# Text norm in the tree's table, tree indices spread by reads from DRAM, two operator pieces on 128 rows

## The chip, the cores and the metric

The kernel runs on one core of a Trainium2 chip. A core has five engines with their own instruction streams, which wait for one another by semaphores: PE (matmul, with PEld for the loads of its weights), DVE (VectorE), ACT (ScalarE), POOL (GpSimd) and SP (SyncE, which here only issues DMAs). The metric is the device time of one execution in microseconds; lower is better.

## The reference

64 images and 64 texts become 133 tokens each of width 64: 5 from an image (a convolution by windows and a gelu), 128 from a table of 2048 text structures. A table row is the root of a binary tree with 8 leaves:

```
h = _layer_norm(comp_emb[leaf_ids], gamma, beta)
off = 0
while h.shape[1] > 1:
    n = h.shape[1] // 2
    ops = op_emb[op_ids[:, off:off + n]]
    cat = jnp.concatenate([ops, h[:, 0::2], h[:, 1::2]], axis=-1)
    h = _layer_norm(jnp.einsum('nkc,cd->nkd', cat, W_bin) + b_bin, gamma, beta)
    off += n
root = h[:, 0]
out = root[struct_indices]
```

(structures 0 and 1 give zeros). Then one transformer layer follows on all 64 x 133 tokens, in float32: `h = h + attention(_layernorm(h))`, with 8 heads of width 8, whose scores mix `q.k`, `(q.k)**2` and `(qr(q).qr(k))**2` by a 1x1 convolution ahead of the softmax, and `h = h + ffn(_layernorm(h))`, with a shared expert and 8 others, the top 2 of them by a router.

`qr(q)` is the orthonormal basis of the 133x8 matrix of one head. The kernel gets it from the 8x8 Gram matrix and the top 8 rows (the 5 image tokens and the first 3 text tokens).

## The kernel before, in words

Two texts make a pair, and there are 32 pairs (`PAIRS`). Bound to one core, the program has these stages, each written once per engine:

- **Tree** (`tree` on PE, ACT, DVE and POOL; slots 0 to `TS + 1` = 9). A slot takes 2 x 128 structures (`u` = 0, 1) through level 0 (8 nodes), the slot before through level 1 (4 nodes, half of these structures' second level) and the one before that through level 2 (the root). Leaf and operator vectors are picked by matmuls with one-hot matrices, in three bf16 pieces of a table that sum to float32: `level0` makes for each node 3 operator matmuls (L1342, 64 rows) and 12 leaf matmuls (L1355); `upper` makes 3 operator matmuls and one float32 product with the turned children (L1382). `turn` (L1369) transposes the children into bank 5, from where ACT copies them (L946, L953). The level's norm is ACT's square and square root (L932, L937), DVE's sum, reciprocal and product (L1197, L1202, L1205), and POOL's gain and offset (L783, L786).
- **One-hots.** The one-hots (`hots`, L1137 to L1141 on DVE) need a structure's indices on all 128 partitions. `pick_ids` (L1128, DVE) masks one of 16 rows, `spread` (L1322, PE) multiplies it with ones into banks 0 to 3, and `copy_ids` (L913, ACT) copies the result.
- **Roots.** SP stores the roots of a slot in `root_dram` (L700). When all are stored, POOL gathers them: 64 indirect DMAs (L807), one for each text, 128 rows each, straight into `h_txt`. Four semaphores count 16 texts each.
- **Tokeniser.** PE L1413 and L1418, ACT's gelu, DVE's copies; then `weights`, which lays out the layer's weights on DVE.
- **Norm and pairs.** `norm1(0)` is the layernorm of the image tokens (10 partitions), `norm1(1)` to `norm1(4)` that of 16 gathered texts each. Between them run the pairs (`first`, 8 at a time): ACT stages the normed rows, PE transposes them (L1440, L1441), DVE copies them to `hs`, ACT copies these to `hn_t`, PE makes q and k of the text rows (L1447) and of the 5 image rows (L1448), DVE adds the biases (L1268, L1270), PE makes the Gram matrices (L1456: 8 matmuls, half from each kind of row), and DVE masks and reduces them into `gall` (L1276, L1282). Ahead of each group of 8 pairs PE makes 10 or 6 matmuls 128x512 whose result is not used (`keep_warm`, L1463).
- **Factorisation.** PE lays `gall` and the top rows beside each other (L1488, L1492), `factorise` on DVE makes a Cholesky factor in 8 pivots (L415, L422, L424) and the signs. Meanwhile POOL adds the projection's bias to `h_txt` and `h_tok` (L825, L826) and makes the first pair's keys (L835, L841).
- **Attention** of the 32 pairs, the router, the experts. They hold the span from about 380 us on.

Each engine runs its instructions in the order in which they are written. A float32 matmul is issued as two instructions, each with its own weight load (where a row counts matmuls, it counts these).

## Time and profile before

| | us |
|---|---|
| median of 3 runs | 1441.99 |
| lowest, highest | 1433.79, 1442.0 |
| profiled execution (its span) | 1433.96 (1432.2) |

| stretch, us | what runs | bound |
|---|---|---|
| 0 to 27 | loads, tables, first one-hots | DMA, then a chain of DVE, ACT, PE |
| 27 to 156 | tree, 10 slots | PE |
| 156 to 171 | tokeniser | PE |
| 171 to 199 | weights, layernorm of the image tokens | DVE |
| 199 to 321 | pairs with the four norms of the texts | PE and DVE in turn |
| 321 to 380 | factorisation | DVE |
| 380 to 1432 | attention, router, experts | PE |

The page gives the busy time of each engine, the same in 40 slices with the clock that PE was granted, and the chain of work that ended last. The trace under it answers for a stretch (busy time, clock, DMA share), for a line, or with the instructions in order of time; a merged row there gives its start, the time it covers, and a count.

### The profile page before, as it was taken

To read this page: it belongs to the slowest core of one execution; us is meant where nothing else is said; L and a number is where in the kernel's file an instruction comes from. 1 tells how busy PE (TensorE), PEld (TensorE's weight loads), DVE (VectorE), ACT (ScalarE), POOL (GpSimd) and SP (SyncE) were. 2 spreads that over 40 slices of the span, in tenths; PEclk is the share of its full clock that TensorE was granted. 3 is DMA by queue.
4 is the path that set the end of the run, shared out by engine and by line. 5 is a ranking of instruction groups with operands and counts; after the bars stand their busy time and mean duration, and the time that the engine had idled before them with its cause. 6 is when DMAs were issued, how large, how long until landed. Compare 5 with 4: busy or idle time off the path is not lost.

```text
span 1432.2 us, 40302 instructions
## 1 busy us (share of the span) xinstructions
PE 1268.0 (89%) x14839; PEld 939.1 (66%) x14839; DVE 983.7 (69%) x2271; ACT 745.2 (52%) x1661; POOL 644.8 (45%) x705
## 2 busy tenths in 40 slices
PE   4999749991499999999999999999718999999998
PEld 2777525551367767777777777777517888888887
DVE  5553278787477877778777787778765666666665
ACT  2443222220266666666666666666325666666665
POOL 1232577005268778877788777887300000000000
PEclk9955869995699999999999999999859999999999
DMA  8300011000000000000000000000003333333332
GB/s 101 58 6 4 19 23 24 1 4 2 2 6 6 6 3 4 4 4 4 2 4 4 4 2 4 4 2 0 1 26 110 102 123 101 98 110 118 98 98 69
DMA packets 51712, 48.64 MB, mean 34 GB/s; under 512 B 40624, under 2 KB 46512, under 8 KB 47568
## 3 DMA queue, kind: packets, MB, share of 16 engines
q1 hardware_dynamic: 49616, 45.89, 12.1%
q0 software_dynamic: 2048, 2.10, 0.8%
q8 instruction: 31, 0.51, 0.1%
q14 instruction: 17, 0.14, 0.0%
HBM read 42.81 MB, written 2.98 MB: 32 GB/s over the span
## 4 chain that ended last, share of the span: by engine, by line
PE 80%; DVE 13%; ACT 4%; issue 2%; DMA 1%; POOL 0%; SPq 0%; DVEq 0%; ACTq 0%; POOLq 0%
PE bank L1676 11%; PE bank L1694 11%; PE bank L1544 9%; PE bank L1518 9%; PE bank L1576 5%; PE bank L1532 4%; PE bank L1355 3%; DVE arena L464 3%; PE bank L1559 3%; PE bank L1456 2%; ACT arena L1029 2%; PE bank L1342 1%; PE bank L1322 1%; PE bank L1447 1%; PE bank L1448 1%
## 5 line engine op out<-in xcount | busy, mean ns | idle before, releaser
L1107 ACT ACTIVATE arena<-bank,b_col 128x266 f32<-128x266 f32 x576 | 233.0, 483 | 144.7 <-PE bank L1676 144.6
L595 DVE TENSOR_TENSOR arena<-arena 128x532 f32<-128x532 f32 x256 | 179.2, 710 | 121.8 <-ACT arena L1107 109.4
L1029 ACT ACTIVATE arena<-bank 128x798 f32<-128x798 f32 x192 | 160.6, 837 | 93.2 <-PE bank L1518 92.0
L1518 PE MATMUL bank<-arena 64*128 64x133 f32 x2304 | 180.0, 288 | 10.8 <-ACT arena L1029 10.2
L1676 PE MATMUL bank<-arena,w_both 64*128 64x133 f32 x2304 | 176.3, 291 | 0.9 <-DVE arena L583 0.9
L903 POOL COPY arena<-hn_t 128x133 f32 (+1 forms) x32 | 9.6, 302 | 353.9 <-PE bank L1676 349.8
L1518 PEld LDWEIGHTS bank<-arena 64*128 64x128 f32 x2304 | 145.9, 187 | 33.0 <-ACT arena L1029 15.1
L1694 PE MATMUL bank<-arena,w_s 128*64 128x133 f32 x2304 | 165.3, 283 | 0.0
L1676 PEld LDWEIGHTS bank<-arena,w_both 64*128 64x128 f32 x2304 | 145.0, 189 | 24.4 <-ACT arena L1107 11.7
L464 DVE TENSOR_SCALAR arena<-bank,score_c 128x798 f32<-128x798 f32 (+2 forms) x128 | 103.7, 830 | 75.8 <-PE bank L1544 75.7
L1544 PE MATMUL bank<-arena,mix 64*64 64x399 f32 x1536 | 150.9, 507 | 0.0
L1694 PEld LDWEIGHTS bank<-arena,w_s 128*64 128x64 f32 x2304 | 128.8, 137 | 16.3 <-ACT arena L1107 0.2
L835 POOL TENSOR_TENSOR arena<-arena,head_of 128x2304 f32<-128x2304 f32 x32 | 133.1, 4158 | 6.9 <-ACT arena L1008 6.9
L872 POOL TENSOR_TENSOR arena<-arena 128x399 f32<-128x399 f32 x64 | 66.3, 1035 | 124.9 <-ACT arena L1052 124.9
L502 DVE TENSOR_REDUCE arena<-arena 128x266 f32<-128x1596 f32 x32 | 98.5, 3079 | 1.1
L1532 PE MATMUL bank<-arena 64*128 64x133 f32 x1152 | 88.2, 285 | 3.7 <-DVE arena L464 1.1
L485 DVE TENSOR_TENSOR arena<-arena,bank 128x1197 f32<-128x1197 f32 x64 | 86.5, 1395 | 0.7 <-PE bank L1596 0.7
L1532 PEld LDWEIGHTS bank<-arena 64*128 64x128 f32 x1152 | 73.4, 188 | 14.5 <-DVE arena L464 12.5
L1544 PEld LDWEIGHTS bank<-arena,mix 64*64 64x64 f32 x1536 | 49.3, 132 | 46.7 <-issue 35.3
L1052 ACT ACTIVATE arena<-arena 128x1197 f32<-128x1197 f32 x64 | 76.5, 1195 | 4.9 <-DVE arena L485 4.8
L1034 ACT ACTIVATE arena<-bank 128x384 f32<-128x384 f32 x96 | 43.4, 489 | 62.9 <-PE bank L1559 62.9
L807 POOL DMA_INDIRECT h_txt<-root_table,arena x64 | 65.7, 1026 | 21.2 <-issue 19.2
(329 smaller groups left out, 2339.5 us busy)
## 6 DMA issues: line engine op xcount, KB each, us to landing
arena<-gate_table SPq DMA_DIRECT2D x32, 1064.0 KB
arena<-hn_t SPq DMA_DIRECT2D x32, 66.5 KB, 1.8
out_dram<-arena SPq DMA_DIRECT2D x64, 32.0 KB
arena<-in_x_dram SPq DMA_DIRECT2D x1, 1344.0 KB, 15.9
arena<-in_x_dram SPq DMA_DIRECT2D x1, 1328.0 KB, 18.5
w_both<-in_L_ffn_W1p_dram SPq DMA_DIRECT2D x2, 512.0 KB
h_txt<-root_table,arena POOLq DMA_INDIRECT x64, 2.4
out_dram<-arena SPq DMA_DIRECT2D x64, 1.2 KB
```

What stands on the lines that cost most here:

```text
L464: ins = nc.vector.tensor_scalar(ll[u][:, :, RUN * j + lo:RUN * j + lo + n, :].rearrange("p b t n -> p b (t n)"), psum[:, 2:4, lo * N:(lo + ...
L485: nc.vector.tensor_tensor(ll[p1][:, b, 0:TILES], ll[p1][:, b, 0:TILES], bank[7][:, b * N:b * N + N].unsqueeze(1).to_broadcast([P, TILES, N ...
L502: nc.vector.tensor_reduce(ll[u][:, :, TILES, :], ll[u][:, :, 0:2 * RUN, :].rearrange("p b t n -> p b n t"), AX.X, ALU.max).then_inc(ev("to ...
L595: nc.vector.tensor_tensor(h, h, gates[par][:, e].unsqueeze(1).to_broadcast([P, 2, 2, N]), ALU.mult).then_inc(ev("weighted"), 1)
L835: nc.gpsimd.tensor_tensor(kbd[par], kk[par].unsqueeze(2).to_broadcast(shape), head_of[:, :].unsqueeze(1).unsqueeze(3).to_broadcast(shape), ...
L1029: nc.scalar.activation(sq[i % 2][(u + i // 2) % 2], psum[:, 0:2, 0:W], ACT.Square).then_inc(ev("sq_done"), 1)
L1107: nc.scalar.activation(hg[e][:, c].rearrange("p (b n) -> p b n", b=2), psum[:, 2 * (e % 3):2 * (e % 3) + 2, c * N:c * N + N], ACT.Gelu, bi ...
L1518: ins = mm(bank[half.start // D][:, x * N:x * N + N], kbd[u][half].rearrange("p s h k -> p (s h k)")[:, lo:lo + P], q[u][half, b, :], star ...
L1532: mm(bank[2 + b][:, x * N:x * N + N], linb[u][half].rearrange("p s o k -> p (s o k)")[:, lo:lo + P], qq[u][half, b, :], start=x == 0, stop ...
L1544: ins = mm(bank[2 + b][other if b else half, 0:W], mix[half, x, :], sq[b][(u + j) % 2][half, x, :], start=False, stop=k == 1)
L1676: ins = mm(bank[2 * (e % 3) + b][:, c * N:c * N + N], w1_both[half, e, c * P:c * P + P], x_s[u][half, :], start=True, stop=True)
L1694: ins = mm(bank[6][b * D:b * D + D, 0:N], w2_s[:, e, c, :], hg[e][:, c, b * N:b * N + N], start=False, stop=e == EXPERTS and c == 1)
```

## The change

- **Text norm in the table.** `root_dram` gets two rows of 64 for each structure: the layernorm of the root and the root with the projection's bias. DVE makes the norm in the tree's slots, one slot later than the root (`root_moments` with `bn_stats` and `bn_aggr`, `root_norm`; ACT one square root), POOL the other one. A slot (10) is added. The gathers bring both into `token_rows` (512 bytes for each row), and ACT copies the second half to `h_txt` (`copy_roots`, L990 after). `norm1` is left only for the image tokens.
- **Pairs.** PE makes `hn_t` from the gathered rows by matmuls with the identity, two for a pair; ACT copies from PSUM to `hn_t`. q and k and the Gram matrices are made of the text rows alone. The image tokens are turned once, ahead of the pairs (64 small matmuls, L1445 after), and their share of the Gram matrices is made on DVE (`gtok`, nine 128x512 products and sums), and added in `factorise`. The groups are of 10, 10, 8 and 4 pairs. `keep_warm` is gone.
- **Indices.** ACT stores the casted indices in `ids_dram`, waits, and issues in each slot two DMAs that read one row of it into all 128 partitions (`load_ids`). `pick_ids`, `spread` and `copy_ids` are gone.
- **Operator pieces.** Two of the three operator pieces lie below each other on 128 rows, and the one-hot compares with an index that counts 0 to 63 twice (`iota_op`): 2 matmuls instead of 3.
- **POOL.** The add to `h_txt` is gone, that to `h_tok` stands before the last 8 gathers.
- Semaphores that are used once are merged into one for each engine (`once`).

```diff
-            def copy_ids(s, u):
-                act.wait_ge(ev("ids_bc"), 2 * s + u + 1)
+            def load_ids(s, u):
                 need(act, ev("hot"), 2 * s + u - 1)
-                for i, (lo, hi) in enumerate(ID_PARTS):
-                    ins = nc.scalar.activation(ids_bc[u][:, lo:hi], bank[i][:, 0:hi - lo], ACT.Identity)
-                ins.then_inc(ev("ids_copied"), 1)
+                nc.scalar.dma_start(ids_bc[u], ids_dram[bass.ds(2 * s + u, 1), :].rearrange("a c -> (a c)").partition_broadcast(P)
+                                    ).then_inc(ev(f"ids_loaded{u}"), 16)
...
+            def root_moments(s):
+
+                dve.wait_ge(ev("roots_raw"), s + 2)
+                nc.vector.tensor_reduce(mark[:, 0:1], eps_col[:, :], AX.X, ALU.max)
+                for u in range(2):
+                    ins = nc.vector.bn_stats(root_st[:, u, :], root_raw[:, u, :])
+                ins.then_inc(ev("root_stats"), 1)
+                dve.wait_ge(ev("root_stats"), s + 1)
+                nc.vector.tensor_reduce(mark[:, 1:2], eps_col[:, :], AX.X, ALU.max)
+                for u in range(2):
+                    ins = nc.vector.bn_aggr(root_mv[:, u, :], root_st[:, u, :])
+                ins.then_inc(ev("root_moments"), 1)
+
+            def root_norm(s):
+                dve.wait_ge(ev("root_std"), s + 1)
+                nc.vector.reciprocal(root_inv, root_std).then_inc(ev("root_inv"), 1)
+                dve.wait_ge(ev("root_inv"), s + 1)
+                need(dve, ev("roots_stored"), 16 * s)
+                for u in range(2):
+                    ins = nc.vector.tensor_scalar(root_rows[:, u, 0, :], root_raw[:, u, :], root_mv[:, u, 0:1],
+                                                  root_inv[:, u:u + 1], ALU.subtract, ALU.mult)
+                ins.then_inc(ev("roots_normed"), 1)
...
             def first(s, u):
                 p1 = 1 - u
                 if within(s, 0, PAIRS):
-                    pe.wait_ge(ev("staged"), s + 1)
-                    need(pe, ev("hs_ready"), s - 1)
-                    pe.transpose(bank[u][:, 0:TXT], st_txt[u].rearrange("p a b -> p (a b)"), ident[:, :])
-                    pe.transpose(bank[u][:, TXT:TXT + 2 * TOK], st_tok[u].rearrange("p a b -> p (a b)"),
-                                 ident[0:2 * TOK, 0:2 * TOK]).then_inc(ev("hs_mm"), 1)
+                    need(pe, ev("hn_t_ready"), s - 1)
+                    for b in range(2):
+                        ins = mm(bank[u][b * D:b * D + D, 0:TXT], token_rows[:, 2 * s + b, 0, :], ident[:, :],
+                                 start=True, stop=True)
+                    ins.then_inc(ev("hs_mm"), 1)
```

In the loop of the tree ACT stands like this before (row by row what it issues and waits for; L913 is `copy_ids`, L946 and L953 the copies of the turned levels, L932 and L937 square and root of level 0):

```order
L913 ACTIVATE arena<-bank 128x512 [waits hot]
L913 ACTIVATE arena<-bank 128x512
L913 ACTIVATE arena<-bank 128x448 x2
L944 REGISTER_ALU
L52 REGISTER_ALU [waits kids0]
L946 ACTIVATE arena<-bank 128x512 [waits level1]
```

and after (L913 is `load_ids` now, L950 and L957 the copies, L936 the square):

```order
L913 DMA arena<-id_table 128x1920
L948 REGISTER_ALU
L52 REGISTER_ALU [waits kids0]
L950 ACTIVATE arena<-bank 128x512 [waits level1]
L52 ISA
L913 ISA [waits hot]
L913 DMA arena<-id_table 128x1920
L52 REGISTER_ALU [waits kids1]
L957 ACTIVATE arena<-bank 128x256 [waits level2]
L936 ACTIVATE arena<-bank 128x512 [waits var0,level0]
```

Eight copies of a slot have become two DMAs; the second still waits for `hot`, ahead of the copy L957 and of level 0's square.

On DVE the loop of the tree after begins with `root_moments` (L1207 to L1214), ahead of `hots` (L1137):

```order
L1207 TENSOR_REDUCE mark<-eps_col 128x1 [waits roots_raw]
L1209 BN_STATS arena<-arena 128x6 x2
L1211 REGISTER_ALU
L1212 TENSOR_REDUCE mark<-eps_col 128x1 [waits root_stats]
L1214 BN_AGGR arena<-arena 128x2 x2
L1132 ISA
L1137 TENSOR_SCALAR arena<-arena,iota_col 128x1024 [waits level2,half0,ids_loaded0]
```

and before with `hots` itself (then `pick_ids`, L1128):

```order
L52 REGISTER_ALU [waits half0,ids_copied]
L1137 TENSOR_SCALAR arena<-arena,iota_col 128x1024 [waits level2]
L1137 TENSOR_SCALAR arena<-arena,iota_col 128x1024
L1139 TENSOR_SCALAR arena<-arena,iota_col 64x512
L1141 ISA
L1141 TENSOR_SCALAR arena<-arena,iota_col 128x384
L52 ISA
L1128 ISA [waits ids_bc]
L1128 TENSOR_SCALAR arena<-arena,ident 16x1920
```

So `hots` now stands behind a wait for POOL's `roots_raw`.

A pair on DVE before (L1260, L1262 the copies to `hs`, L1268, L1270 the biases):

```order
L1260 COPY arena<-bank 128x128 [waits hn_t_ready,qk_mm,hs_mm]
L1262 COPY arena<-bank 64x5 x2
L1268 TENSOR_TENSOR arena<-bank,b_qk_rows 128x256 [waits gram_mm,qk_mm]
L1270 TENSOR_TENSOR arena<-bank,b_qk_rows 5x256
L1276 TENSOR_TENSOR arena<-bank,head_of 128x128 [waits gram_mm]
```

and after, behind the work on the image tokens that stands ahead of the pairs:

```order
L1281 TENSOR_TENSOR arena<-bank,b_top 128x320 [waits pe_once]
L1287 TENSOR_TENSOR arena<-arena 128x512 [waits dve_chain] x2
L1290 TENSOR_TENSOR arena<-arena 128x512 [waits dve_chain]
L1287 TENSOR_TENSOR arena<-arena 128x512 [waits dve_chain]
L1290 TENSOR_TENSOR arena<-arena 128x512 [waits dve_chain]
L1287 TENSOR_TENSOR arena<-arena 128x512 [waits dve_chain]
L1290 TENSOR_TENSOR arena<-arena 128x512 [waits dve_chain]
L1287 TENSOR_TENSOR arena<-arena 128x512 [waits dve_chain]
L1290 TENSOR_TENSOR arena<-arena 128x512 [waits dve_chain]
L1297 TENSOR_TENSOR arena<-bank,b_qk_rows 128x256 [waits qk_mm,dve_chain]
```

Three of the operations of a pair are gone, and nine wide ones stand once ahead of all pairs.

## Rows read from the trace of the kernel before

**Rows 1.** Busy time by stretch: us, PE, PEld, DVE, ACT, POOL, clock, DMA, GB/s.

```profile
97.44:114.43 16.99, 16.99 (x165) 12.38 (x165) 8.17 (x19) 6.94 (x17) 4.45 (x7) 0.50 0.02 4
...
142.30:156.07 13.77, 7.24 (x49) 6.27 (x48) 3.89 (x13) 3.38 (x10) 6.26 (x10) 0.66 0.05 11
...
206.80:320.65 113.85, 110.95 (x767) 57.35 (x765) 89.81 (x275) 27.27 (x99) 31.45 (x43) 1.00 0.05 11
...
320.65:344.00 23.35, 6.62 (x56) 6.05 (x56) 17.76 (x12) 2.13 (x8) 21.20 (x4) 0.50 0.01 4
...
380.00:1432.00 1052.00, 991.67 (x12539) 763.31 (x12538) 747.06 (x1656) 648.90 (x1403) 512.75 (x539) 0.97 0.12 38
```

**Rows 2.** Timeline of PE in the tree: start us, us, operation.

```profile
27.28 1.75 PE L1322 MATMUL bank<-arena,ones 16*128 16x512 bf16 x4 [5.95 <-issue]
...
61.67 0.98 PE L1322 MATMUL bank<-arena,ones 16*128 16x512 bf16 x4
...
97.44 1.78 PE L1322 MATMUL bank<-arena,ones 16*128 16x512 bf16 x4
...
100.44 0.82 PE L1355 MATMUL bank<-arena 128*128 128x64 bf16 x12
...
101.47 0.82 PE L1355 MATMUL bank<-arena 128*128 128x64 bf16 x12
...
103.13 1.10 PE L1369 MATMUL bank<-ident,arena 128*128 128x128 f32 x4
```

**Rows 3.** Groups by line and shape, 206 to 322 us: busy, mean ns | idle.

```profile
L1463 PE MATMUL bank<-w_both,ident 128*128 128x512 f32 x64 | 28.4, 597 | 0.0
...
L1282 DVE TENSOR_REDUCE arena<-arena 64x128 f32 x56 | 21.1, 376 | 4.2
...
L1268 DVE TENSOR_TENSOR arena<-bank,b_qk_rows 128x256 f32<-128x256 f32 x32 | 13.6, 425 | 3.6 <-PE bank L1448 2.8
...
L1276 DVE TENSOR_TENSOR arena<-bank,head_of 128x128 f32<-128x128 f32 x32 | 9.3, 292 | 3.7 <-PE bank L1456 1.6
```

**Rows 4.** The gathers' line: duration ns min/median/max, first and last start, landing.

```profile
L807 POOL DMA_INDIRECT h_txt<-root_table,arena x64: 943/947/2902, 160.6 to 244.6; - x64
...
DMA to landing us min/median/max: 2.3/2.4/4.3
```

**Rows 5.** Issues of DMAs: count, KB each, us to landing.

```profile
arena<-in_x_dram SPq DMA_DIRECT2D x1, 1344.0 KB, 15.9
```

**Rows 6.** Timeline of ACT and DVE in a slot of the tree.

```profile
87.35 0.60 ACT L946 ACTIVATE arena<-bank 128x512 f32<-128x512 f32 x1 [3.05 <-PE bank L1369]
...
93.70 0.60 ACT L932 ACTIVATE arena<-bank 128x512 f32<-128x512 f32 x1 [2.49 <-PE bank L1355]
...
99.15 1.43 DVE L1137 TENSOR_SCALAR arena<-arena,iota_col 128x1024 bf16<-128x1024 bf16 x2
...
100.92 0.53 DVE L1141 TENSOR_SCALAR arena<-arena,iota_col 128x384 bf16 x1
```

**Rows 7.** Timeline of DVE: memsets and layernorm of the tokens.

```profile
185.62 0.91 DVE L1288 MEMSET arena<- 128x1024 f32 x1 [0.16 <-issue]
...
186.99 2.22 DVE L1243 TENSOR_REDUCE arena<-h_tok 10x32 f32<-10x2048 f32 x1
...
196.75 2.28 DVE L1251 TENSOR_TENSOR arena<-arena 10x2048 f32<-10x2048 f32 x1
```

**Rows 8.** Timeline of PE behind the pairs.

```profile
321.68 3.68 PE L1488 MATMUL bank<-ident,arena 128*128 128x64 f32 x16
...
325.29 1.98 PE L1492 MATMUL bank<-wqk_top,arena 128*64 128x64 f32 x32
```

**Rows 9.** Timeline of the factorisation, DVE and POOL.

```profile
330.90 10.03 DVE L422 TENSOR_TENSOR arena<-arena 128x952 f32<-128x952 f32 x1
...
339.19 3.78 POOL L841 TENSOR_TENSOR arena<-arena,lin_a 128x1152 f32<-128x1152 f32 x1
...
345.00 1.61 DVE L422 TENSOR_TENSOR arena<-arena 128x816 f32<-128x816 f32 x1
```

More of the change, by code:

```diff
@@ L786, in affine @@
                 nc.gpsimd.tensor_tensor(lv_g[level], lv_g[level], beta_bc.unsqueeze(1).to_broadcast(shape),
[L787 removed]
+                                        ALU.add).then_inc(ev(f"leveled{level}" if level < 2 else "roots_raw"), 1)
             def tree(s, _):
@@ L958, in tree @@
                         root(level, s - level)
-            slots(act, 0, 3, TS - 1, TS + 2, 1, tree)
-            act.wait_ge(ev("tok_mm"), 1)
+                if within(s - 3, 0, TS):
+                    act.wait_ge(ev("root_moments"), s - 2)
+                    need(act, ev("root_inv"), s - 3)
+                    nc.scalar.activation(root_std, root_mv[:, :, 1], ACT.Sqrt, bias=eps_col[:, :]).then_inc(ev("root_std"), 1)
+            slots(act, 0, 3, TS - 2, TS + 3, 1, tree)
+            act.wait_ge(*once("tok_mm"))
@@ L988, in _, with copy_roots @@
-            for g in range(4):
-                norm1(g + 1)
-                act.wait_ge(ev("hn_ready"), g + 2)
-                slots(act, 8 * g, max(8 * g, 4), 8 * g + 8, PAIRS + 1 if g == 3 else 8 * g + 8, 2, first)
+                    act.wait_ge(ev("hs_mm"), s + 1)
+                    nc.scalar.activation(hn_t[:, bass.ds(s, 1), 0:TXT], bank[u][:, 0:TXT].unsqueeze(1),
+                                         ACT.Identity).then_inc(ev("hn_t_ready"), 1)
+            def copy_roots(g, lo, hi):
+                act.wait_ge(ev(f"gathered{g}"), 32 * (hi - lo))
+                nc.scalar.activation(h_txt[:, 2 * lo:2 * hi, :], token_rows[:, 2 * lo:2 * hi, 1, :], ACT.Identity).then_inc(
+                    ev("h_copied"), 1)
@@ L994, in copy_q @@
+            for g, (lo, hi) in enumerate(GROUPS):
+                slots(act, lo, max(lo, 2), hi, hi, 2, first)
+                if hi < PAIRS:
+                    copy_roots(g, lo, hi)
             def copy_q(t, par):
@@ new lines, in _ @@
+            ins.then_inc(once("tok_in")[0], 1)
+            nc.vector.memset(gall, 0.0)
+            ch.step(nc.vector.memset(top, 0.0))
+            dve.wait_ge(*once("tok_in"))
+            for b in range(2):
+                half = slice(b * D, b * D + D)
+                ins = nc.vector.tensor_copy(top[half, 0:TOK, b, :], hn_t[half, :, TXT:N].rearrange("p t n -> p n t"))
+            ins.then_inc(once("top_tok")[0], 1)
+            dve.wait_ge(*once("ytok_mm"))
+            ch.step(nc.vector.tensor_tensor(
+                ytok, bank[5][:, 0:TOK * D].rearrange("p (t h c) -> p h t c", t=TOK, h=H),
+                b_top[:, :].rearrange("p (h c) -> p h c", h=H).unsqueeze(2).to_broadcast([P, H, TOK, HD]), ALU.add))
@@ L1254, in first @@
+            shape = [P, H, HD, HD]
+            outer = yt[:, 0:H * HD * HD].rearrange("p (h r c) -> p h r c", h=H, r=HD)
+            for t in range(TOK):
+                ch.step(nc.vector.tensor_tensor(outer if t else gtok, ytok[:, :, t, :].unsqueeze(3).to_broadcast(shape),
+                                                ytok[:, :, t, :].unsqueeze(2).to_broadcast(shape), ALU.mult))
+                if t:
+                    ch.step(nc.vector.tensor_tensor(gtok, gtok, outer, ALU.add))
             def first(s, u):
@@ L1285, in first @@
                     ins.then_inc(ev("gall_ready"), 1)
-            nc.vector.memset(gall, 0.0)
-            nc.vector.memset(top, 0.0)
-            norm1(0)
-            for g in range(4):
-                norm1(g + 1)
-                slots(dve, 8 * g, max(8 * g, 4), 8 * g + 8, PAIRS + 2 if g == 3 else 8 * g + 8, 2, first)
+            for lo, hi in GROUPS:
+                slots(dve, lo, max(lo, 4), hi, PAIRS + 2 if hi == PAIRS else hi, 2, first)
             dve.wait_ge(ev("hn_t_ready"), PAIRS)
```

453 lines of the change are left out of this document (216 added, 237 removed).

## The prediction

> **What bounds the kernel now.** I read the times first: the profiled execution took 1433.96 us (span 1432.2), 8.0 below the median of the three runs, 1441.99. The sum below is made against the profiled one. Then the busy time by stretch, to see which stages the diff touches. From 380 us on nothing changes but the names of semaphores; those 1052 us [rows 1] I leave alone. Everything is decided in the first 380, in four stages.
>
> The tree, slots 0 to 9. Slot 0 starts with the spread at 27.28 [rows 2] and the last two slots run 142.30 to 156.07. The slot from 97.44 to 114.43 is PE for all of its 16.99 us at a granted clock of 0.50 [rows 1]. In it, the spread's four matmuls take 1.71, a group of 3 operator and 12 leaf matmuls takes 1.03 (100.44 to 101.47), so 0.068 each, the turn of level 0 1.0 to 1.1 [rows 2]. The clock column is to be read with care: it prints 1.00 from the start, but the spread at 27.28 takes 1.75 us like that at 97.44, while that at 61.67 takes 0.98 [rows 2]. So the tree ran at the lower level (1.2 GHz) for most of its time.
>
> The stage behind it has PE on the tokeniser, then DVE on layernorm, then 32 pairs until 320.65, at 1.00 and PE 110.95 of 113.85 us busy [rows 1]. The pairs wait for each other, for four norms over gathered rows and for `keep_warm` (28.4 us from 206 us on) [rows 3]. The gathers are not the bound: they start at 160.6 and the last is issued at 244.6, one per 1.3 us [rows 4].
>
> Last, the factorisation, which is DVE with PE idle.
>
> **The change, part by part.** *Start of the tree.* The two picks and the spread ahead of level 0 go (level 0 started at 29.0, behind the spread). In their place ACT stores the indices, waits for the store, and loads them 128 times over. A load of x issued beside these takes 15.9 us to land [rows 5], so the 491 KB loads share busy DMA engines; an estimate from those 1344 KB in 15.9 us, with half the rate for the ids, is 3 to 11 us for the first two loads. `hots(0, 0)` is ahead of the table's split on DVE, so a late load delays that too. I take level 0 from 27.5, a gain of 1.5 (range: 4 gained to 6 lost).
>
> *Slots at the lower clock.* Two spreads go (3.4), and 8 + 6 of the three-piece groups lose one matmul of 0.068 (1.0): 16.99 - 4.4 = 12.6. The spread used to cover the copy of the turned level 0 on ACT, which the turn of level 1 waits for: bank 5 is shared. That copy is 0.60 on ACT [rows 6] and about 0.9 with its handovers, and now stands bare: 13.5. Beside this runs a loop of ACT and DVE. From the square at 93.70 to the end of `hots` at 101.45 are 7.75 us [rows 6]; behind it stand now, on DVE, `root_norm` (three small operations, 0.8), the wait for POOL's affine that `root_norm` itself holds back (1.0), `root_moments` (1.0) and the other `hots` (1.35); then ACT, whose id load waits for that `hots`, can copy and square again (0.6). That is 12.5 from slot 3 on, whatever PE's clock is. So a rise of the clock gives little, and I take 13.0 for slots 3 to 7, 7.7 for slot 0 (8 groups of 0.96), 12.5 and 12.3 for slots 1 and 2: 97.5 in all, to 125.0 instead of 142.30. The tail of 13.77 [rows 1] loses 0.3: PE is free at 138.5 instead of 156.07, **17.6 gained**.
>
> *From there to the end of the pairs.* Call PE free T. Before, the last layernorm operation of the tokens ended at 199.03, T + 43.0, with two memsets of 1.4 in between [rows 7]. After, tokeniser, layernorm and weights are the same work in another order: T + 41.5. PE then turns the tokens, 64 matmuls, 128 passes. The nearest rows are passes with 64 weight columns in alternating halves, 32 in 1.98 us (0.062), and with 128 columns, 16 in 3.68 (0.23) [rows 8]: 7.9 by the first, half of the second per pass gives 14.7. The shape is that of the first, I take 7.9. DVE copies (0.7), clears (1.4), copies `top` (0.6); PE multiplies (1.3); DVE adds the bias (0.5) and makes nine 128x512 products and sums. For these the bounds are 2.28 us per 2048 elements [rows 7], 0.57 each, and 1.61 per 816 [rows 9], 1.0 each: 5 to 9, I take 7. DVE can take pairs from T + 61.
>
> A pair costs DVE the bias add (0.425), the mask (0.292) and two reductions (0.376 each) [rows 3], with gaps 1.6 us. The copies to `hs`, the 5-row add and half of the gram passes are gone, and the four norms, so PE's part is about 1.6 to 1.7 too. 32 pairs give 51.2, the last two slots and ACT's copies of the raw roots 3.5: the pairs end at T + 115.7. **Gathers**: root norm and the wider store put their start at T + 7.4 (before T + 4.5). 64 of 1.25 with the stalls seen before (160.6 to 245.9 for all) are 85, the add to `h_tok` that now stands before the last eight costs 4.6 (uncovered: POOL waits for nothing else), landing 2.4 [rows 4]: T + 99, and the last four pairs with their drain T + 110. That is below 115.7, so the gathers stay hidden by about 6. The pairs end at 254.2 instead of 320.65: of the 66.4 gained, 17.6 are the tree's and **48.8 this stage's**.
>
> *Factorisation.* DVE's first product takes 10.03 us, while the next, six sevenths of its size, takes 1.61 [rows 9]: POOL's tensor work lay on it (one of its four is at 339.19 [rows 9]). Two of these four, the bias adds to `h_txt` and `h_tok`, are now gone or done earlier. The two that make keys are left, and would end about 10.5 us behind the last pair, some 12 us earlier than before. Then DVE has its first pivot's product, subtraction and scaling still to do; that stage ends at 15 us instead of 23.35 [rows 1]: **8.0 gained** (5 to 11). The Trainium skill (GPSIMD Engine Reference, section 1, Specifications) says that GpSimd's SBUF interfaces are shared with VectorE, in contention with DVE operations of two SBUF inputs. These rows agree; by the same rule the nine new products would slow the gathers beside them, and the 6 us of slack would go.
>
> *At nothing:* the merged semaphores, `bp_all` one load earlier on SP (0.4 us at the start), ACT's copies to `h_txt` (ACT is idle for most of the pairs; if it were not, 1.2 each), and the bias folded into the root rows on POOL.
>
> Sum: 17.6 + 48.8 + 8.0 = 74.4; 1434.0 - 74.4 = 1359.6. Two of three runs of before lie 8 above the profiled one, so I say **1361**.
>
> **The rivals.** *A, the pairs stay at the lower clock.* `keep_warm` is deleted, and PE has waited for DVE before the pairs. For it: in 320.65 to 344.00, PE busy 6.62 of 23.35, the clock is 0.50 [rows 1]. Against it: PE would be busy nearly without gaps in the pairs, as at 1.00 before. Price: PE's pair of 1.65 becomes 2.1 (if weights overlap as in the 0.062 row) to 3.3 (all doubled); 34 slots give 15 to 56 more: 1376 to 1417, middle 1385. 16%. The Trainium skill (TensorE: Matmul & The Clock Gate, "Loop structure matters more than you think") says that the loop nest decides whether matmuls stay warm; by it this rival is the case if the pairs come with waits in them.
>
> *B, the gathers are the bound after all:* rows of 512 bytes and DVE work beside them make one gather 1.55 instead of 1.33. Then T + 115.7 becomes about T + 125: 1370. Against it: POOL's 0.947 is the same for almost all 64 [rows 4], whatever DVE did. 10%.
>
> *C, the tree goes faster:* the clock rises often, and the roots' chain hides: 10.5 per slot, 15 less, 1345. For it: the spread at 61.67 shows the higher level inside the tree [rows 2], and PE's part of a slot would be near 8 there. 10%.
>
> *D, the other side: the tree is paced by its id loads.* Each of two buffers needs load, `hots` and an issue on ACT in one slot. It decides from a slot of 13.0 + 74.4 / 8 = 22.3 us, that is a load of 20 us or more; at 30 it gives 1434 + 80 = 1514. Against it: 15.9 us were needed for 1344 KB in a crowd [rows 5], and in the slot at 97.44 the DMA engines are 0.02 busy [rows 1]. 2%.
>
> *E, nothing moves* because DVE's loop and the gathers take all: 1%. My forecast: 61%.
>
> **How the numbers follow.** Low end: C with 5 more from the rest, 1338. High end: A's middle and the bounds of the turned tokens (+7), 1392. That leaves out A's upper half, D and E. The likeliest case's own range is 1348 to 1373. Faster by over 1% (below 1427.6) are all but D, E and nothing of A: 0.96; within 1% 0.02; slower 0.02. One per cent is about what a measurement of this kernel can tell from no change.
>
> **What would show it.** After: slots of the tree 12 to 14 us apart, no slot below 11; DVE's first bias add of the pairs at about 200 (T + 61); pairs 1.6 apart on DVE, clock 1.00; the last gather issued before the last pair begins; DVE's first 952-element product below 4 us. Slots over 15 or `hots` waiting for a DMA landing would make the tree's part wrong; a clock of 0.50 through the pairs, or DVE waiting for PE there, the second part.

## The result, and the profile after

| | before | after |
|---|---|---|
| median, us | 1441.99 (1433.79 to 1445.13, 4 runs) | 1345.96 (1343.13 to 1346.36, 4 runs) |
| span of the profiled execution, us | 1432.2 | 1344.4 |
| mean granted clock | 0.924 | 0.926 |

After over before: 0.9335, 95% interval 0.930 to 0.937. The gain is 96 us by the medians and 87.8 by the two profiled spans; the trace of before lies 8 us under its median, that of after does not lie under its own. The stages below are compared by the traces.

The stages of after, as busy time by stretch (us, then PE, PE's weight loads, DVE, ACT, POOL, each with its count; granted clock; DMA share; GB/s). The first eight are slots 0 to 7 of the tree, the ninth is its tail, then: to DVE's first pair; the pairs; the first pivot; the rest of the factorisation; attention; experts. In slot 0 the clock column prints 1.00 as it did before [rows 2], although its first groups run at the lower level (they start 0.74 us apart, see below).

```profile
28.73:37.27 8.54, 4.67 (x112) 4.58 (x113) 4.18 (x11) 0.90 (x2) 0.00 (x0) 1.00 1.24 240
37.27:45.69 8.42, 6.79 (x133) 6.43 (x133) 5.82 (x12) 1.77 (x4) 2.31 (x3) 0.80 0.78 211
45.69:56.69 11.00, 7.93 (x142) 7.48 (x143) 6.74 (x15) 2.56 (x6) 3.66 (x5) 0.84 0.94 230
56.69:69.06 12.37, 7.58 (x142) 7.08 (x143) 7.67 (x24) 2.91 (x8) 4.94 (x8) 0.86 0.33 88
69.06:81.23 12.17, 7.92 (x142) 7.47 (x143) 8.15 (x27) 3.10 (x9) 4.90 (x7) 0.86 0.27 93
81.23:94.06 12.83, 9.53 (x144) 9.15 (x145) 8.14 (x27) 3.39 (x10) 5.35 (x8) 0.69 0.26 87
94.06:105.25 11.19, 8.70 (x144) 8.37 (x143) 7.69 (x26) 3.12 (x9) 4.25 (x7) 0.75 0.20 56
105.25:114.82 9.57, 8.06 (x142) 7.38 (x142) 6.11 (x22) 3.21 (x9) 4.89 (x7) 0.82 0.06 16
114.82:128.47 13.65, 7.35 (x41) 6.21 (x42) 6.58 (x31) 3.75 (x12) 7.01 (x12) 0.57 0.07 20
128.47:189.96 61.49, 34.26 (x294) 25.65 (x294) 31.16 (x82) 7.38 (x13) 43.49 (x45) 0.67 0.18 47
189.96:241.65 51.69, 41.75 (x433) 23.65 (x433) 44.51 (x129) 11.33 (x32) 28.84 (x38) 0.93 0.13 36
241.65:254.16 12.51, 5.70 (x36) 5.16 (x36) 7.40 (x11) 2.76 (x9) 6.36 (x2) 0.50 0.02 6
254.16:288.82 34.66, 2.13 (x9) 1.74 (x10) 27.45 (x78) 1.50 (x7) 0.14 (x1) 0.50 0.00 0
288.82:980.50 691.68, 639.85 (x7646) 468.35 (x7646) 526.07 (x1177) 416.19 (x828) 504.76 (x512) 0.96 0.01 3
980.50:1344.40 363.90, 353.32 (x4896) 296.14 (x4896) 222.69 (x480) 232.93 (x576) 9.08 (x30) 0.98 0.34 104
```

Beside [rows 1]: the slot was 16.99 us at a clock of 0.50 with PE busy for all of it; now it is 8.4 to 12.8 at 0.69 to 0.86 (slots 1 to 7), with PE idle for a sixth to two fifths of it. PE is free of the tree at 128.47 instead of 156.07: **27.6 gained**. From there to the end of the pairs it takes 113.2 instead of 164.6: **51.4**. The first pivot ends 12.51 behind the pairs instead of 23.35: **10.8**. Behind it 2.0 are lost: attention takes 2.2 more (691.68 against 689.51), the rest 0.2 less. What costs the 2.2 is not known. Together 87.8.

What a group of level 0 is now (timeline of PE: start, the time covered, operation):

```profile
28.73 0.29 PE L1353 MATMUL bank<-arena 128*128 128x64 bf16 x2 [6.70 <-DVE arena L1181]
28.83 0.83 PE L1366 MATMUL bank<-arena 128*128 128x64 bf16 x12
29.47 0.29 PE L1353 MATMUL bank<-arena 128*128 128x64 bf16 x2
...
32.01 0.22 PE L1353 MATMUL bank<-arena 128*128 128x64 bf16 x2
32.07 0.51 PE L1366 MATMUL bank<-arena 128*128 128x64 bf16 x12
32.42 0.22 PE L1353 MATMUL bank<-arena 128*128 128x64 bf16 x2
```

A group is 0.74 us from start to start (28.73 to 29.47) at the lower level (1.2 GHz) and 0.41 at the higher (2.4 GHz). Before it was 1.03 at the lower [rows 2]. One matmul of fifteen went, and 28% of the time. The prediction did not have this: it took off a fifteenth.

ACT in the slot of 12.17 us (start, time, operation; in brackets the idle time before it and who ended it):

```profile
66.22 0.60 ACT L936 ACTIVATE arena<-bank 128x512 f32<-128x512 f32 x1 [1.59 <-PE bank L1366]
...
73.82 0.34 ACTq L913 DMA_DIRECT2D arena<-id_table  x1
74.36 0.60 ACT L950 ACTIVATE arena<-bank 128x512 f32<-128x512 f32 x1 [3.40 <-DVE arena L1140]
77.64 0.34 ACTq L913 DMA_DIRECT2D arena<-id_table  x1
78.11 0.39 ACT L957 ACTIVATE arena<-bank 128x256 f32<-128x256 f32 x1 [3.16 <-DVE arena L1140]
78.39 0.59 ACT L936 ACTIVATE arena<-bank 128x512 f32<-128x512 f32 x1
```

PE has turned level 0 by 72.5 (its four transposes start at 71.86), but ACT's copy (L950) stands behind an id load that waits for the one-hots, and starts at 74.36. From square to square (66.22 to 78.39) it is 12.17: the loop of the prediction (12.5) is there.

### The profile page after: what moved, and what is told of

The parts are those of the page before. It is cut to its first block, busy times and chain, and to the rows that moved or that the text cites. A ratio compares the mean times of both kernels' runs of the same rounds, so it can differ in the third digit from the quotient of the medians.

```text
span 1344.4 us, 39193 instructions
## 1 busy us (share of the span) xinstructions
PE 1148.6 (85%) x14463; PEld 887.1 (66%) x14463; DVE 932.7 (69%) x2190; ACT 698.9 (52%) x1537; POOL 635.4 (47%) x711
## 3 DMA queue, kind: packets, MB, share of 16 engines
q1 hardware_dynamic: 49616, 46.41, 12.8%
## 4 chain that ended last, share of the span: by engine, by line
PE 70%; DVE 17%; ACT 4%; issue 3%; DMA 2%; POOL 1%; DVEq 0%; SPq 0%; ACTq 0%; POOLq 0%
PE bank L1687 12%; PE bank L1705 11%; PE bank L1529 9%; PE bank L1555 9%; PE bank L1587 5%; PE bank L1543 4%; DVE arena L465 4%; PE bank L1570 2%; ACT arena L1033 2%; DMA arena<-id_table 1%; PE bank L1420 1%; PE bank L1366 1%; PE bank L1616 1%; PE bank L1612 1%; PE bank L1702 1%
## 5 line engine op out<-in xcount | busy, mean ns | idle before, releaser
L1529 PE MATMUL bank<-arena 64*128 64x133 f32 x2304 | 180.7, 289 | 10.8 <-ACT arena L1033 10.3
L813 POOL DMA_INDIRECT arena<-root_table,arena x64 | 64.6, 1010 | 21.8 <-issue 19.1
```

Source lines behind the costliest of these rows:

```text
L1529: ins = mm(bank[half.start // D][:, x * N:x * N + N], kbd[u][half].rearrange("p s h k -> p (s h k)")[:, lo:lo + P], q[u][half, b, :], star ...
```

## The experiments

Twelve kernels, each against the kernel before on the same chip. The span is that of the profiled execution (after: 1344.4; before: 1432.2).

| kernel | edit | median, us | span |
|---|---|---|---|
| `e1_ops64` | after, operator pieces three on 64 rows | 1364.03 | 1364.8 |
| `e11_three128` | after, three pieces on 128 rows | 1345.01 | 1342.1 |
| `e12_before128` | before, three pieces on 128 rows | 1401.49 | 1399.2 |
| `e10_before_ids` | before, indices from DRAM | 1423.92 | 1426.3 |
| `e2_spread16` | after, extra matmuls of 16 rows in the tree | 1350.76 | 1349.2 |
| `e3_spread128` | the same on 128 rows | 1348.24 | 1346.1 |
| `e4_loads` | after, id loads behind ACT's copies | 1334.33 | 1331.9 |
| `e5_tree` | e4, PE and DVE reordered in the slot | 1336.16 | 1333.5 |
| `e6_early` | after, tokens turned earlier | 1340.26 | 1338.3 |
| `e7_warm` | e6 and PE kept busy | 1339.85 | 1335.7 |
| `e8_pool` | after, more POOL work in the factorisation | 1352.04 | 1351.1 |
| `e9_best` | e4, e7, POOL's add behind the gathers | 1328.36 | 1325.6 |

The runs of one variant lie within 6 us of each other, but those of the kernel before spread from 1424 to 1460 over all rounds (its median was 1442 to 1445 in each), so the ratios to before are uncertain by 0.5 to 0.9%. The variants ran in other rounds than after itself. So differences of 5 us between variants are read with the traces, and each kernel has one trace.

**Operator pieces: rows or count?** My prediction gave a matmul that goes 0.068 us. Undone in after:

```diff
-                for x in range(2):
-                    mm(o, hot, tab_op[:, x, :], start=x == 0, stop=False)
+                for x in range(3):
+                    mm(o, hot, tab_op[0:rows, x, :], start=x == 0, stop=False)
...
-                    op_terms(o, op_hot[:, u, k * P:k * P + P])
+                    op_terms(o, op_hot[:, u, k * P:k * P + P], OPS)
```

> The changed kernel with one part undone: the operator table in three pieces on 64 rows again, so 14 more matmuls per slot of the tree, 8 of them on 64 rows with the one-hot of 64 rows. In the changed kernel the tree's slots were 8.5, 8.4, 11.0, 12.4, 12.2, 12.7, 11.3 and 10.3 us, at granted clocks of 1.00 to 0.69. Theory 1 (matmuls that use few rows of the array keep the clock at the lower level): the granted clock in the slots falls to 0.5 to 0.6, the first slots become 12 to 13 us instead of 8.5, and the whole is 8 to 15 us longer. Theory 2 (the clock has nothing to do with the rows; PE's work only grows by 14 x 0.034 us at the higher level): 0.5 per slot in the first three and less behind them, where the loop of ACT, DVE and POOL sets the pace: 1 to 3 us longer, clock as before.

Measured: ratio to before 0.9427 (0.936 to 0.949) instead of 0.9335, 18 us more by the medians, 20.4 by the spans. Both theories fell short of that (8 to 15, and 1 to 3).

PE's timeline of `e1_ops64`, a group of level 0 and one of an upper level (whose operator matmuls use 128 rows in every version):

```profile
61.56 0.82 PE L1365 MATMUL bank<-arena 128*128 128x64 bf16 x12
62.32 0.34 PE L1352 MATMUL bank<-arena 64*128 64x64 bf16 x3
62.59 0.82 PE L1365 MATMUL bank<-arena 128*128 128x64 bf16 x12
63.23 0.35 PE L1352 MATMUL bank<-arena 128*128 128x64 bf16 x3
63.38 0.67 PE L1392 MATMUL bank<-arena 128*128 128x64 f32 x2
```

Three operator matmuls with 64 rows take 0.27 to the next start, three with 128 rows 0.15; and twelve leaf matmuls take 0.76 to the next start where 64-row ones follow (61.56 to 62.32), but 0.64 where 128-row ones follow (62.59 to 63.23), as in after (28.83 to 29.47). So going from 128 rows to 64 costs 0.12, and going back 0.12 again: 0.24 per group. The kernel with as many matmuls but no such change:

```diff
-        tab_op = one([2, D], BF16)
+        tab_op = one([3, D], BF16)
...
-                for x in range(2):
+                for x in range(3):
                     mm(o, hot, tab_op[:, x, :], start=x == 0, stop=False)
```

> The changed kernel with three operator pieces again, but all of them on 128 rows (the upper 64 of the table and of the one-hot are zero): as many matmuls as in the kernel with 64-row pieces, without a change of the row count inside a group. In that kernel (1364.0 us against 1346.0) a group of 3 operator and 12 leaf matmuls took 1.03 us at the lower level and 0.65 at the higher; in the changed kernel the group of 2 and 12 takes 0.75 and 0.41. Theory 1 (what costs is going from 64 to 128 rows and back inside each group, 0.2 us, and the slots that grow by it): a group takes 0.80 and 0.44, slots of 8.5 to 12.5, the whole 0 to 4 us over the changed kernel. Theory 2 (it is the number of matmuls): groups near 1.0 and 0.65 and the whole 15 to 20 us over it, as with 64 rows.

Measured: 1345.01, as after; its groups start 0.80 apart at the lower level and 0.44 at the higher, as theory 1 had it. One matmul more per group is worth nothing in the time; the row count is worth 18 us. And the same edit in the kernel before, with everything else left:

```diff
-        op_hot = one([2, 4 * P], BF16, OPS)
+        op_hot = one([2, 4 * P], BF16)
-                    op_terms(o, op_hot[:, u, k * P:k * P + P], OPS)
+                    op_terms(o, op_hot[:, u, k * P:k * P + P], P)
```

> The kernel before with one thing changed: its three operator matmuls for level 0 go over 128 rows instead of 64 (upper half zero). Spreads, picks, count of matmuls and everything behind the tree stay. Theory 1 (the row count's change costs 0.2 us per group, 8 groups in a slot): PE is the bound of the tree there, so 1.6 to 1.8 us per slot and 13 to 15 us in all faster, more if the clock rises with it (up to 40). Theory 2 (nothing in the row count; my prediction gave this part 0.068 us per matmul that goes, and here none goes): no difference within 4 us.

Measured: 1401.49, 0.9756 of before (0.966 to 0.985), so faster, with the size open between 1.5 and 3.4%: 33.0 us less by the spans, 41 by the medians of its round. By the traces all of it is in the tree, which PE leaves at 122.40 instead of 156.07. Windows from one square of level 0 to the next in `e12_before128`:

```profile
65.69:77.19 11.50, 10.13 (x167) 8.13 (x166) 8.74 (x20) 6.66 (x17) 4.78 (x6) 0.85 0.03 6
77.19:87.08 9.89, 8.55 (x167) 6.91 (x166) 7.97 (x19) 6.50 (x17) 4.79 (x6) 1.00 0.03 7
87.08:96.97 9.89, 8.61 (x167) 6.89 (x166) 6.93 (x18) 6.50 (x18) 4.78 (x6) 1.00 0.03 7
```

9.89 us instead of 16.99 with the same 167 or so matmuls. At the lower level the row changes account for 8 x 0.24 = 1.9 of the 7.1; the other 5.2 go with the clock, which stays at the higher level in these two slots (0.85 in the one above them). The Trainium skill (TensorEngine Tiling (Array Packing), "Key Properties") says that a change of the tiling mode drains TensorE; by that rule, if 64 rows count as another mode, the 64-row matmuls between 128-row ones would pay twice per group, and the rows of `e1_ops64` agree, with 0.12 us each.

**What lowers the clock?** The spread's matmuls use 16 rows. As work alone, twice in a slot:

```diff
+            def extra():
+                for i in range(4):
+                    mm(bank[i][:, 0:480], flat[0:16, 0:P], flat[0:16, 0:480], start=True, stop=True)
```

> The changed kernel with the PE work of the spread put back as work alone: twice in a slot of the tree four matmuls of 16 rows x 480 columns in bf16 into banks that nothing reads, with no wait. Before the change these took 0.98 us at the higher level and 1.75 at the lower, so 2 to 3.5 us per slot, 15 in all. Theory 1 (few rows lower the clock): the granted clock goes to 0.5 in the tree, PE is the bound in every slot, slots of 15 to 16.5 us as before the change, 30 to 40 us longer. Theory 2 (only the time counts): PE has 6.5 + 2 us of work in a slot of 12.2 that the loop sets, so slots 3 to 7 stay and the first grow by 2: 4 to 8 us longer. Theory 3 (the more PE is busy, the lower the clock, whatever the rows): as theory 1 here, and the same in the kernel with 128 rows.

> As the kernel with the extra matmuls of 16 rows, but on all 128 rows: the same count, columns and type, the same place, results unused. Theory 1 (few rows lower the clock): clock as in the changed kernel (0.7 to 1.0) or higher, 3 to 8 us longer at most, far from the 16-row kernel. Theory 2 (only the time counts): the same 4 to 8. Theory 3 (a busy PE is given the lower level whatever the rows): 30 to 40 us longer, as with 16 rows.

Measured: 1350.76 and 1348.24, so 4.8 and 2.3 over after: the first is in the 4 to 8 of the theory that only the time counts, the second below it. Neither lowers the clock. From the first square of level 0 to the last its mean is 0.85 in `e2_spread16` and 0.93 in `e3_spread128`, against 0.81 in after (one slot of each, first `e2_spread16`):

```profile
82.36:94.24 11.88, 9.38 (x156) 7.70 (x155) 7.86 (x26) 3.00 (x11) 4.88 (x7) 0.91 0.30 94
```

```profile
79.14:91.02 11.88, 9.16 (x165) 7.59 (x164) 7.87 (x26) 2.99 (x10) 4.74 (x7) 1.00 0.32 94
```

So few rows as such (theory 1) and a busy PE as such (theory 3) are both out; `e12_before128` keeps the spreads of 16 rows and runs at 1.00, and in the pairs before PE was busy for 110.95 of 113.85 us at 1.00 [rows 1]. The remaining part, indices from DRAM without the new operator matmuls:

```diff
-                for i, (lo, hi) in enumerate(ID_PARTS):
-                    ins = nc.scalar.activation(ids_bc[u][:, lo:hi], bank[i][:, 0:hi - lo], ACT.Identity)
+                nc.scalar.dma_start(ids_bc[u], ids_dram[bass.ds(2 * s + u, 1), :].rearrange("a c -> (a c)").partition_broadcast(P)
+                                    ).then_inc(ev(f"ids_loaded{u}"), 16)
```

> The kernel before with one part of the change alone: the indices by reads from DRAM, without picks, spreads and ACT's copies of them; operator matmuls still three on 64 rows, no norm at the roots. My prediction's account of the tree gives for this part: spreads 3.4 us per slot gone, no roots' loop, PE at the lower level 13.5 per slot, so 8 slots from 27.5 to 131 instead of 142.3: 10 to 12 us faster than before. If the clock follows the spreads of 16 rows (theory 1), PE is at the higher level for most of the tree and slots are 9 to 11 us: 35 to 45 us faster than before. If 64-row operator matmuls are enough to hold it down, it is 10 to 15. The stages behind the tree are those of before.

Measured: 1423.92, 0.9845 of before (0.978 to 0.991). The size is uncertain: 19 us by the medians of its round, but 5.9 by the spans (the profiled run was the slowest of its four); in the trace the last square of level 0 comes 7.7 earlier. A slot in it, and one of `e1_ops64` that shows that 64-row groups can also run at the higher level:

```profile
74.86:89.34 14.48, 13.62 (x160) 11.55 (x157) 7.12 (x17) 3.14 (x8) 4.44 (x6) 0.50 0.21 74
```

```profile
90.49:103.28 12.79, 9.34 (x159) 7.92 (x157) 7.86 (x26) 3.09 (x9) 4.88 (x7) 0.87 0.31 96
```

14.48 is what the prediction's terms give for this part alone (16.99 - 3.4 + 0.9 = 14.5; the 13.5 of the expectation took the operator pieces off too). In each of these kernels both levels occur in the tree; in the three with 64-row groups (before, `e1_ops64`, `e10_before_ids`) the lower one lasts for most of it, by the starts of their groups, in the others it does not. That the row change brings the lower level is shown by `e12_before128`, which changes nothing else on PE. Why it does is not settled: no run separates the pauses that it makes from other effects.

**The loop of ACT and DVE.** The loads moved behind the copies:

```diff
-                if within(s + 1, 0, TS):
-                    load_ids(s + 1, 1)
                 if within(s - 1, 0, TS):
...
+                if within(s + 1, 0, TS):
+                    load_ids(s + 1, 1)
```

(and `load_ids(s + 2, 0)` behind the square of level 0.)

> The changed kernel with ACT's two id loads of a slot moved behind its copies: the first behind the copy of the turned level 0, the second behind the square of level 0. In the changed kernel that copy waits 1.8 us in each slot from slot 3 on (PE has turned level 0 at 72.5, the one-hots end at 73.7, the load is issued, the copy starts at 74.36), because the load ahead of it waits for the one-hots. Theory 1 (this wait is on the loop that paces slots 3 to 6): slots 3 to 5 of 12.2 to 12.7 us become 10.3 to 11, the whole 5 to 8 us shorter. Rival (PE at the lower level has 10 to 11 us of work per slot, and the loop's other waits stand behind): 1 to 3 us shorter. Rival 2 (the loads are later and the one-hots wait for them, 5.4 us to landing): no gain.

Measured: 1334.33 (1333.68 to 1334.99), 11.6 less than after and more than theory 1 had (5 to 8); PE leaves the tree at 117.09, 11.3 sooner. Two slots of `e4_loads`, square to square:

```profile
61.94:72.05 10.11, 7.97 (x145) 7.37 (x143) 7.01 (x23) 3.33 (x10) 4.48 (x6) 0.84 0.35 105
72.05:81.43 9.38, 7.26 (x146) 6.66 (x144) 7.04 (x22) 3.18 (x9) 4.88 (x7) 0.92 0.27 97
```

What was 12.2 became 9.4 to 10.2. PE at 0.84 has 8 us of work in such a slot, so it was never the bound in slots 3 to 5 of after. Next, with DVE's one-hots ahead of the roots' moments too, PE's second half of level 0 moves up:

```diff
-                if within(s - 2, 0, TS):
-                    turn(1, s - 2, bank[5][:, 0:256])
                 if within(s, 0, TS):
                     level0(s, 1)
+                if within(s - 2, 0, TS):
+                    turn(1, s - 2, bank[5][:, 0:256])
```

> As the kernel with the loads behind the copies, and two more moves in the tree: PE does the second half of level 0 between the turn of level 0 and the turn of level 1 (so it no longer stands idle 2 to 3 us per slot for ACT's copy), ACT copies the turned level 1 behind the square of level 0, and DVE makes the next one-hots before the roots' moments (which wait 1.0 us for POOL). Worked out from the changed kernel's rows: norm of level 0 to the affine's end on POOL 2.8, turn 0.7, half of level 0 1.7, square to norm 3.0: 8.4 us at the higher level, 10 to 11.5 at the lower. Theory 1 (the loop of waits, not PE, paced the tree): slots of 9 to 10.5, PE free of the tree 13 to 20 us sooner than at 128.4, and the gain arrives at the end in full. Rival (PE's own work at the lower level, or DVE with 8 us busy per slot, takes over): 6 to 10 us. Rival 2 (the gathers start earlier too, so they don't become the bound; if they do, the gain stops at what they leave).

Measured: 1336.16, no better than `e4_loads`. Its PE shows where the wait went:

```profile
76.74 0.66 PE L1384 MATMUL bank<-ident,arena 128*128 128x128 f32 x4 [0.71 <-POOL arena L789]
78.60 0.29 PE L1357 MATMUL bank<-arena 128*128 128x64 bf16 x2 [1.20 <-DVE arena L1144]
```

The second half of level 0 no longer waits for ACT's copy, but for DVE's one-hots (L1144), which DVE has at the end of its slot. That is the rival: DVE is busy for 8.3 of 10.4 us.

**Ahead of the pairs.** The turn of the tokens moves ahead of the convolution's matmuls:

```diff
+            pe.wait_ge(*once("hn_ready"))
+            for t in range(PAIRS):
...
+            ins.then_inc(once("tok_turned")[0], 1)
             pe.wait_ge(*once("conv_ready"))
```

> The changed kernel with PE's turn of the tokens moved ahead of the convolution's small matmuls. In the changed kernel the tokens' norm is ready at 162.8 us, but PE stands idle until the convolution's factors at 168.1, and turns the tokens from 171.36 to 178.4 at the lower level, with DVE waiting 7.1 us for it. Expected: the turn runs from 162.9 to 169.9, the small matmuls behind it end 1.7 later than before, DVE's copy of the turned tokens starts at 173.1 instead of 178.4, and the pairs and the end come 4 to 5.5 us sooner. Rival (the gathers become the bound: the last group of pairs needs the gather that is issued at 223.0 and lands at 225.4, with the add to the tokens' rows standing 4.7 us in their way; its pairs would want it at about 227): nothing lost at 5, all further gain lost.

Measured: 1340.26, span 6.1 less, of which 1.7 had come before PE left the tree, where nothing was changed; the stage from there to the end of the pairs is 4.0 shorter. The gain came, and the rival too (PE, `e6_early`):

```profile
221.26 0.45 PE L1473 MATMUL bank<-arena 128*64 128x64 f32 x8 [0.27 <-DVE arena L1297]
223.85 0.69 PE L1459 MATMUL bank<-ident,arena 128*64 128x128 f32 x4 [2.13 <-DMA arena<-root_table,arena]
224.47 1.22 PE L1465 MATMUL bank<-wqk_pair,hn_t 128*128 128x256 f32 x2
```

Ahead of the last four pairs PE waits 2.13 us for a gather, and the pairs behind that wait run at the lower level again (1.22 against 0.70). Then PE is kept busy as well:

```diff
+            def keep_warm(n):
+                for _ in range(n):
+                    mm(bank[7][:, :], ident[:, :], w1_both[:, 0:2, :].rearrange("p a b -> p (a b)"), start=True, stop=True)
+            keep_warm(12)
...
+            keep_warm(8)
```

> As the kernel with the early turn, and PE kept busy by matmuls that nobody reads: 12 of 128x512 in the pause before the tokens' turn (150.5 to 162.8), 8 behind the product of the top rows, while DVE makes its nine products. This tests my rival A, the lower level ahead of the pairs. In the changed kernel the turn took 7.0 us at 0.50 and the first two and a half pairs 2.2 each instead of 1.57. If the level follows what PE did just before: the turn takes 3.6 to 4.5 us, DVE's copy starts at 171.4 (then bound by DVE's own factors), and the first pairs are 1.57 apart: 2 to 4 us beyond the early turn. Rival: the last group of pairs then waits for the gathers (landing at 225.4, wanted at 223 to 224): of the 2 to 4 only 0 to 2 arrive. Other rival: the extra matmuls stand in PE's way, 0 to 3 us longer.

Measured: 1339.85. By the medians that is no difference from `e6_early` (0.4); by the spans it is 2.6 less, and the stage to the end of the pairs is 1.5 shorter. Neither reading holds in full: the turn took 5.31 instead of 7.00, and the first pairs ran at the higher level, but the last eight extra matmuls held PE until DVE had waited 2.87 us for its first pair.

**POOL on DVE's products.**

```diff
+            for i in range(2):
+                nc.gpsimd.tensor_tensor(kbd[1], kk[0].unsqueeze(2).to_broadcast([P, 2 * SLOTS, H, 8]),
...
+                pool.wait_ge(ev("extra"), i + 1)
```

> The changed kernel with two more products of 128x2304 on GpSimd behind its keys, 4.16 us each, into a buffer that is overwritten later: they lie beside the first pivots of DVE's factorisation, where the additions to the rows lay before the change. The reading of the prediction (DVE's first 952-element product took 10.03 us because GpSimd's work lay on it, 1.85 in the changed kernel without): the product and what follows it stretch until GpSimd is done at about 259, DVE's product takes 5 to 10 us, and the whole is 4 to 9 us longer. Rival (the 10.03 had another cause): the product stays at 1.85 and nothing moves, since GpSimd is not waited for until 288.

Measured: 1352.04, span 6.7 more. DVE in after, then in `e8_pool`:

```profile
251.12 1.85 DVE L423 TENSOR_TENSOR arena<-arena 128x952 f32<-128x952 f32 x1
253.01 1.15 DVE L425 TENSOR_TENSOR arena<-arena 128x952 f32<-128x952 f32 x1
```

```profile
250.70 5.58 DVE L423 TENSOR_TENSOR arena<-arena 128x952 f32<-128x952 f32 x1
256.31 4.99 DVE L425 TENSOR_TENSOR arena<-arena 128x952 f32<-128x952 f32 x1
```

3.0 us of DVE's work become 10.6 beside two products on POOL that nobody waits for. So POOL's tensor work can stretch DVE's first pivot by as much as the 10.03 in [rows 9], as the prediction read it.

**All together.**

`e4_loads` and `e7_warm` in one, and POOL's add moved:

```diff
-                if b == B - 9:
-                    pool.wait_ge(*once("hn_ready"))
...
+            pool.wait_ge(*once("hn_ready"))
+            nc.gpsimd.tensor_tensor(h_tok[:, :, :], h_tok[:, :, :],
```

> Three edits on the changed kernel together: ACT's id loads behind its copies (alone 12 us), the early turn with the matmuls that keep PE busy, and GpSimd's add to the tokens' rows behind the last gather instead of ahead of the last eight (4.7 us off the gathers' path). If the gains add up: 12.5 + 5 + 3 = 20, a span near 1324. If the gathers are the bound now (their path shrinks by 12.5 with the tree and 4.7 by the add; the pairs want the last group 20 us earlier): 2 to 4 us less, 1327. In the trace the sign of it is an idle time of PE or DVE ahead of the last four pairs that ends with a gather's landing.

Measured: 1328.36 (1327.05 to 1329.55), 0.9216 of before (0.916 to 0.927); 17.6 below after, 18.8 by the spans. No engine waited for a gather: the last was issued at 206.0, the last pair's Gram passes began at 221.6. The gains add up. By the medians the two parts gave 11.6 and 6.1 alone, 17.7 together. By the spans it is 12.5 and 8.7, but 2.5 of the 8.7 had come before PE left the tree, where `e7_warm` changes nothing. It is faster than both kernels of the case.

## Why the prediction was right, and where it was 15 us off

The time lies in the range (1338 to 1392) and 2 below the likeliest case's own (1348 to 1373). Forecast was 74.4 off the profiled span of 1432.2, that is 1357.8, and the span is 1344.4: of these 13.4 us the tree has 10.0, the pairs' stage 2.6 and the factorisation 2.8, and 2.0 went the other way. The rest of the 15 is mostly the 1.4 that I had added for the median. Each of the three stages gained more than forecast.

- *Start*, forecast 27.5, range to 6 lost: measured 28.73. DVE waited 3.34 us for the first id load. The step's size was off by 1.2, its mechanism (the loads share busy DMA engines) was right.
- *Slots*, forecast 7.7, 12.5, 12.3, then 13.0 each, 97.5 in all: measured 8.5, 8.4, 11.0, 12.4, 12.2, 12.8, 11.2, 9.6, 86.1 in all. This is **the term that was mis-sized**, in three pieces.
  - Slots 1 and 2 (5.4 of the 11.4): I took PE as the bound, at the lower level with groups of 0.96 (1.03 less one matmul of 0.068, which is 1.03 / 15). The share of a matmul was the wrong price, since it spread the row changes over all fifteen: a group is 0.74. And PE did not stay at the lower level; it was busy for 6.8 of 8.4 and 7.9 of 11.0 us.
  - Slots 6 and 7 (5.2): the loop ends earlier than I said, for there are no indices of a slot 8 to load: one of ACT's two loads is gone in slot 6 and both in slot 7, where DVE's one-hots are gone too; ACT's copy at 108.35 waits for PE (1.21), no longer for the one-hots.
  - Slots 3 to 5 (1.6): the loop of 12.5 is there with 12.2 to 12.8, as the text said, "whatever PE's clock is", and `e4_loads` shows it by breaking it.
  - Slot 0 went the other way (0.8 longer), and its 7.7 came near by luck: I had eight groups of 0.96 on PE, but PE is busy for 4.67 and then idle for 3.87, because ACT's square stands behind an id load and DVE's one-hots wait for their indices:

```profile
32.72 0.88 DVE L1137 TENSOR_SCALAR arena<-arena,iota_col 128x1024 bf16<-128x1024 bf16 x2 [2.77 <-DMA arena<-id_table]
34.51 0.60 ACT L936 ACTIVATE arena<-bank 128x512 f32<-128x512 f32 x1 [17.76 <-DVE arena L1140]
37.27 0.22 PE L1353 MATMUL bank<-arena 128*128 128x64 bf16 x2 [3.87 <-DVE arena L1201]
```

  - "No slot below 11" was wrong for slots 1 and 7, and it never fitted the 7.7 of slot 0.
- *Tail*, 13.5: measured 13.65.
- *To the pairs*, T + 61: measured 189.96, T + 61.5. The turn of the tokens took 7.0 (7.9 by the 0.062 row), the nine products 6.5 (7). Both prices chosen between bounds held.
- *Pairs*, 1.6 apart and the end at T + 115.7: measured 1.565 (behind the first three) and T + 113.2.
- *Gathers*: start T + 7.2 (7.4), the last landed at 225.4, T + 97 (99). They were hidden, and `e6_early` shows with its 2.13 us how near they were.
- *Factorisation*, 15: measured 12.5, the 952-element product 1.85 (below 4). POOL's keys ended at 250.84, 9.2 behind the pairs instead of 10.5, and only the scaling (1.43 instead of 0.40) still lay on them. (23.35 - 15 is 8.35; I carried 8.0.)
- *Nothing behind 380*: 2.0 us lost there.
- *Rivals.* A did not come: the first three pairs ran at the lower level, then 1.565 each. (The middle of its 1376 to 1417 is 1396, not 1385, so the high end should have been 11 higher.) B did not come, but begins 5 us further on; beside the nine products five gathers took 1.05 to 1.15 us instead of 0.95, which is 0.9 in all and not the 6 of slack. C (1345, 10%) is the time that came, but not its sum: C had 15 from the tree alone, which gave 10.0, and the other stages gave the rest. Its first half (the clock rises often) is what happened, its second (the roots' chain hides) is not. D: the loads landed in 5.4 us in the median, far from 20, though in slot 0 the tree did wait for them.

Against before by parts, read from the traces: the wider operator matmuls are worth 33 us alone (`e12_before128`) and 20 as the last of the parts (`e1_ops64`); the indices alone 6 to 8, since behind them stand PE's row changes at the lower level (by the medians 41, 18 and 19). My terms had the order reversed: in a full slot 1.0 for the operator pieces, which is 7.6 for the tree, and 2.5 for the indices, which would be 20 in eight such slots.

## What to carry to other kernels

Price a matmul by its neighbours, not by its group's mean: compare starts in a merged timeline between groups of different row counts before costing one matmul of them. If short matmuls on part of the rows stand between full ones, zero rows up to 128 cost nothing that shows in the time here (`e11_three128`), and the change of rows does. Where an in-order engine issues a load that waits, see what copy is queued behind it; moving the loads behind the copies gave 12 us here.

## What the runs showed of the hardware

- Going from 64-row to 128-row matmuls and back costs about 0.12 us each way at the lower level; at the higher a group is 0.65 in `e1_ops64` and 0.44 with as many matmuls and no change (`e11_three128`), so about 0.1 each way.
- A fully busy PE does not by itself get the higher level: before, 16.99 of 16.99 us busy at 0.50 [rows 1]; `e12_before128`, 8.61 of 9.89 busy at 1.00. The Trainium skill (TensorE: Matmul & The Clock Gate, "Loop structure matters more than you think") says that the loop nest decides whether matmuls stay warm, and that back-to-back ones do. By the busy record of before the trace disagrees; but matmul ends are modelled in it, so pauses at the row changes would not show there, and no run settles which it is.
- GpSimd's two-input products made a two-input product of 952 elements on DVE take 5.58 us instead of 1.85, and the one behind it 4.99 instead of 1.15 (`e8_pool`). Beside DVE's two-input products of 512 elements, the issue of a gather on GpSimd took 1.05 to 1.15 us instead of 0.95 (five gathers in after, 183.9 to 189.6); no run tests this alone.
